# Two-layer graph kernel on one core: table steps moved later in layer 0's second chunk, and the first sort's last columns, row buffers and fetch rearranged

### What does this kernel compute?

```
h = relu(layernorm(x));  edge_index = [src, dst]           # x: 3125 x 256, 50000 edges
x = x + (segment_sum((h @ W0)[src] * edge_weight, dst) + b0)
h = relu(layernorm(x))
xt = einsum('ni,rio->rno', h, W1)                          # 8 relations
x = x + relu(segment_sum(xt[edge_type, dst], src) + b1)
```

### Which lines change?

Two parts of the program are edited.

In chunk 1 the table pieces move to later steps: on ACT and PE by one step, on DVE `rstd` and `shift` by two and `hT_lo` by four. `TAIL` grows by one.

In the first sort, from column 75 on (`MORE`), the second weight part is made by DVE, one multiplication for a group of five columns, in place of five ACT instructions. `stage0` gets two row buffers with a semaphore each. The fetch of `back` leaves SP's queue and is issued by POOL right after its 75 scatters. SP's loop over the 25 stores is written out.

```diff
-    TAIL = 27
+    TAIL = 28
+    MORE = 75
-        stage0 = sb_over("rows", "stage0", [P, D], f32, off=(2 + 2 * TU) * D * 4)
+        stage0 = sb_over("rows", "stage0", [P, 2, D], f32, off=(2 + 2 * TU) * D * 4)
...
-            with sp.Fori(0, NB) as b:
+            for b in range(NB):
                 sp.wait_ge(s_staged, b + 1)
-                sp.dma_start(table0[ds(b * P, P), :], stage0[:, :]).then_inc(s_stored0, 16)
-            sp.wait_ge(s_scat, 16 * CQ)
-            sp.wait_ge(s_h[0], 2)
-            sp.wait_ge(s_x1, 2)
-            sp.dma_start(back[:, :, :].rearrange("p t k -> p (t k)"), back_rows).then_inc(s_back, 16)
+                sp.dma_start(table0[b * P:(b + 1) * P, :], stage0[:, b % 2, :]).then_inc(s_stored0[b % 2], 16)
...
+            pool.wait_ge(s_scat, 16 * CQ)
+            pool.wait_ge(s_h[0], 2)
+            pool.wait_ge(s_x1, 2)
+            pool.dma_start(back[:, :, :].rearrange("p t k -> p (t k)"), back_rows).then_inc(s_back, 16)
-            pool.wait_ge(s_stored0, 16 * NB)
+            for k in range(2):
+                pool.wait_ge(s_stored0[k], (NB + 1 - k) // 2 * 16)
...
-                fields = {0: ((3, ew_part[1]), (4, ew_part[2])),
+                if s == 0:
+                    fields = ((4, ew_part[2]),) if cols >= MORE else ((3, ew_part[1]), (4, ew_part[2]))
...
-                        if b:
-                            act.wait_ge(s_stored0, b * 16)
-                        nc.scalar.activation(stage0[:, :], bank_t0(b), ACT.Copy).then_inc(s_staged, 1)
+                        if b > 1:
+                            act.wait_ge(s_stored0[b % 2], b // 2 * 16)
+                        nc.scalar.activation(stage0[:, b % 2, :], bank_t0(b), ACT.Copy).then_inc(s_staged, 1)
...
-                    if t == READY[k] + 9:
+                    if t == READY[k] + 10:
...
-                    if t == READY[k] + 14:
+                    if t == READY[k] + 15:
...
-                        if t == READY[k] + 20 + 2 * g:
+                        if t == READY[k] + 21 + 2 * g:
...
+                    if c >= MORE:
+                        V.tensor_tensor(into[3][:, r, :, :], places[:, r, :, :], over_places(ew16[1], c), ALU.mult)
...
-                    if t == READY[k] + LAG + 4:
+                    if t == READY[k] + LAG + 6:
...
-                    if t == READY[k] + LAG + 5:
+                    if t == READY[k] + LAG + 7:
...
-                    if t == READY[k] + 15:
+                    if t == READY[k] + 19:
...
-                    if t == READY[k] + 12:
+                    if t == READY[k] + 13:
...
-                    half = t - READY[k] - 17
+                    half = t - READY[k] - 18
```

More of the change, by code:

```diff
@@ L56, in gnn_kernel @@
     FIRST = [b * 9 // 2 for b in range(NB)]
-    assert CP % G == 0 and FIRST[-1] < CP
+    MORE = 75
+    assert CP % G == 0 and MORE % G == 0 and FIRST[-1] < CP
     READY = [(EP * CC + (P - 1) * NB) * (k + 1) // (NB * P) for k in range(NB)]
@@ L196, in gnn_kernel @@
         hT0 = sb_over("rows", "hT0", [P, TU, KC, P], f32, off=(2 + TU) * D * 4)
-        stage0 = sb_over("rows", "stage0", [P, D], f32, off=(2 + 2 * TU) * D * 4)
-        rest0 = (3 + 2 * TU) * D * 4
+        stage0 = sb_over("rows", "stage0", [P, 2, D], f32, off=(2 + 2 * TU) * D * 4)
+        rest0 = (4 + 2 * TU) * D * 4
         pay = sb_over("rows", "pay", [EP, CQ, 2], f32, off=rest0)
@@ L313, in gnn_kernel @@
         s_staged = sem("s_staged")
-        s_stored0 = sem("s_stored0")
+        s_stored0 = [sem(f"s_stored0_{k}") for k in range(2)]
         s_stored1 = [sem(f"s_stored1_{u}") for u in range(SG)]
@@ L460, in scaled_fields @@
                 act.wait_ge(s_ohp, group + (col0(s) // G + 1))
-                fields = {0: ((3, ew_part[1]), (4, ew_part[2])),
-                          1: ((2, ew_part[0]), (3, ew_part[1]), (4, ew_part[2])),
-                          2: ((0, hi32[0]), (1, lo32[0])),
-                          3: ((0, hi32[1]), (1, lo32[1]))}[s]
+                if s == 0:
+                    fields = ((4, ew_part[2]),) if cols >= MORE else ((3, ew_part[1]), (4, ew_part[2]))
+                elif s < CH:
+                    fields = ((2, ew_part[0]), (3, ew_part[1]), (4, ew_part[2]))
+                else:
+                    fields = ((0, hi32[s - CH]), (1, lo32[s - CH]))
                 places, into = ring_of(s)
```

### Where does the old version spend its time?

How to read it: one execution, slowest core, us unless ns; L and a number is a source line. 1 busy time by engine, 2 the same in 40 slices (tenths; PEclk the granted TensorE clock), 3 DMA queues, 4 the chain that set the end, 5 groups by cost and what they waited for, 6 DMA issues and landing times.

```text
span 1353.0 us, 25033 instructions
## 1 busy us (share of the span) xinstructions
PE 1026.3 (76%) x5291; PEld 738.2 (55%) x5291; DVE 1017.9 (75%) x3498; ACT 772.1 (57%) x2116; POOL 916.5 (68%) x919
## 2 busy tenths in 40 slices
PE   2588767778778857889899999677777667677766
PEld 2477656656566735667677777444444433333433
DVE  8899769999898898778687765777777765555554
ACT  4899948889788446767677753676766500000000
POOL 1587847777777677666566540777777777777775
PEclk9799979999999979999999999899999987877786
DMA  4011123333333654455556584333333334444442
GB/s 140 2 26 34 30 77 102 101 99 100 105 101 103 90 158 132 148 174 157 156 152 188 152 144 139 100 104 104 105 106 105 105 108 118 116 121 117 116 121 87
DMA packets 83474, 150.16 MB, mean 111 GB/s; under 512 B 18262, under 2 KB 56756, under 8 KB 83380
## 3 DMA queue, kind: packets, MB, share of 16 engines
q0 software_dynamic: 42336, 109.27, 31.1%
q1 hardware_dynamic: 41044, 39.77, 8.8%
HBM read 115.90 MB, written 32.99 MB: 110 GB/s over the span
## 4 chain that ended last, share of the span: by engine, by line
PE 31%; DVE 20%; issue 12%; POOL 11%; ACT 11%; DMA 10%; DVEq 3%; ACTq 0%; POOLq 0%; SPq 0%
POOL rows L428 11%; PE bank L1250 10%; DMA rows<-table,idx 8%; ACT oh_f L468 8%; PE bank L1269 8%; PE bank L1402 7%; PE bank L1241 5%; DVE x_sb L884 4%; DVE oh_m L869 3%; DVE oh_t L819 3%; DVE oh_p L809 2%; DVEq L876 1%; DMA x_sb<-in_x_dram 1%; DVE scan L637 1%; DVE oh_m L872 1%
## 5 line engine op out<-in xcount | busy, mean ns | idle before, releaser
L412 POOL DMA_INDIRECT rows<-table,idx_ring x440 | 437.2, 994 | 197.6 <-issue 118.3
L428 POOL DMA_INDIRECT rows<-table,idx x392 | 374.6, 956 | 163.3 <-issue 99.7
L1269 PE MATMUL bank<-rows,oh_m 128*128 x880 | 331.7, 480 | 138.9 <-DMA rows<-table,idx 64.5
L1250 PE MATMUL bank<-rows,oh_m 128*128 128x256 f32 x880 | 282.9, 407 | 113.1 <-DVE x_sb L884 111.7
L884 DVE TENSOR_TENSOR x_sb<-x_sb,bank 128x256 f32 x880 | 362.9, 412 | 7.4 <-PE bank L1269 5.2
L1241 PE MATMUL bank<-oh_t,oh_f 125*128 125x220 bf16 x2425 | 345.3, 261 | 13.8 <-ACT oh_f L468 10.0
L468 ACT ACTIVATE oh_f<-oh_p,ew_part 125x128 bf16<-125x128 f16 x850 | 324.8, 689 | 28.5 <-DVE oh_p L809 25.6
L1241 PEld LDWEIGHTS bank<-oh_t,oh_f 125*128 125x128 f16 (+1 forms) x2425 | 261.1, 118 | 100.4 <-ACT oh_f L468 16.4
L468 ACT ACTIVATE oh_f<-oh_p,hi 125x128 f16<-125x128 f16 x400 | 269.9, 675 | 79.6 <-DVE oh_p L809 79.5
L1269 PEld LDWEIGHTS bank<-rows,oh_m 128*128 128x128 f32 x880 | 159.0, 218 | 268.7 <-issue 260.9
L468 ACT ACTIVATE oh_f<-oh_p,lo 125x128 f16<-125x128 f16 x400 | 271.3, 678 | 0.0
(11 more groups left out here) (220 smaller groups left out, 750.1 us busy)
## 6 DMA issues: line engine op xcount, KB each, us to landing
table<-stage SPq DMA_DIRECT2D x100, 256.0 KB, 2.4
rows<-table,idx_ring POOLq DMA_INDIRECT x440, 2.9
rows<-table,idx POOLq DMA_INDIRECT x392, 2.8
table<-stage SPq DMA_DIRECT2D x25, 128.0 KB
x_sb<-in_x_dram SPq DMA_DIRECT2D x1, 3072.0 KB
out_dram<-done_first SPq DMA_DIRECT2D x20, 128.0 KB
w_sb<-in_L_gnn_weight_dram SPq DMA_DIRECT2D x2, 1024.0 KB, 15.6
scattered<-pay,place POOLq DMA_INDIRECT x75
```

The source lines that it names most:

```text
L412: pool.indirect_dma_start(out=rows[:, u, :], out_offset=None, in_=table0[:, :], in_offset=bass.IndirectOffsetOnAxis(ap=idx_ring[:, u:u + 1 ...
L428: pool.indirect_dma_start(out=rows1[:, g % RR, :], out_offset=None, in_=table1[:, :], in_offset=bass.IndirectOffsetOnAxis(ap=idx[s % 2][:, ...
L1250: TE.matmul(message_bank(u), oh_m[:, u % OR, :], rows[:, u, :], start=True, stop=True).then_inc(s_msg, 1)
L1269: TE.matmul(message_bank(u), oh_m[:, u % OR, :], rows1_flat[:, ds(slot, D)], start=True, stop=True).then_inc(s_msg, 1)
```

### How fast was the old version?

| piece for block k | engine, line | offset before |
|---|---|---|
| statistics `bn6`, `mv` | DVE L1077, L1080 | 4, 5 |
| square root `st_std` | ACT L546 | 6 |
| `rstd`, `shift` | DVE L1083, L1086 | 8, 9 |
| normalized rows `h_ring` | ACT L556 | 9 |
| two transposes to `transposed` | PE L1391 | 12 |
| copy `hT_hi` | ACT L562 | 14 |
| rest `hT_lo` = transposed - hT_hi | DVE L1092 | 15 |
| 24 matmuls `table_bank` <- hT_hi, hT_lo, W1 | PE L1402 | 17 to 24, three a step |
| four copies `stage1` | ACT L569 | 20, 22, 24, 26 |

### What happened to the run time?

Change in run time: -3.0%.

The changed kernel takes 1315.16 us (median; 1313.46 to 1315.78), the kernel before, run beside it, 1356.01 us (1352.87 to 1359.52): a ratio of 0.9696, 95% interval 0.9674 to 0.9719. The profiled execution took 1313.46 us, 41.3 less than the 1354.78 of before. The forecast was 1326 us in a range of 1314 to 1345. The direction and both mechanisms were right; the gain was some 13 us larger than forecast.

What follows compares the result with a forecast made beforehand. No engine bounds the whole; PE bounds chunk 1, starved by DVE's waits for ACT, and ACT's chain holds the first sort. 1354.8 - 22 (chunk 1) - 6.4 (first sort) = 1326.4, stated as 1326 us, range 1314 to 1345.

Steps and rivals of the forecast that it cites:

- I take four fifths: -22 us: Chunk 1: moving hT_lo and rstd later removes four fifths of 27.3 us of PE idle; ends 0 and -29.
- the clock's last hundredth: Chunk 1: PE's clock, granted at 0.99, may give back its last hundredth of 292 us, lowering 1317 to 1314.
- `rstd` moves by two steps: Chunk 1, DVE: rstd's two-step move gives 2.7 us against waits of 9.7 / 5 = 1.9 us, so they go.
- Cost nothing: Chunk 1: PE's first table matmul waits for hT_lo at no cost; PE's other work (0.43 + 0.19) covers DVE's 0.42 us.
- four steps are 5.4 us: Chunk 1: argument against PE itself waiting for hT_lo: four steps, 5.4 us, exceed the longest wait seen.
- One more tail step costs nothing: Tail of chunk 1: the added step only carries table matmuls that were inside the loop, so 0 us.
- -6.4 us: End of first sort: DVE goes on after back at 174.5 in place of 180.87; ends -2.3 and -8.8.
- 0.14 us for each operation: First sort: each 16-bit DVE operation delays POOL's scatters 0.14 us; ten more cost 1.4, last scatter starts at 169.0.
- Rival 2: First sort: the multiplications hold the scatters for their full 0.55 us; gain there 2.3, total 1330.5 us; chance 0.12.
- rival 3: Chunk 1: the waits only change their name, all 27 us return as PE waits on another engine; 1348.4 us; chance 0.11.
- rival 4: Chunk 1: slower, PE itself waits for hT_lo, 2.7 us in each of 25 blocks; about 1389 us; chance 0.05.
- Rival 1: Chunk 1: half the stalls come back because ACT's lateness is the cause; chunk 1 gains 8, total 1340 us; chance 0.19.

Runs made afterwards that it cites:

- the sort alone: The changed kernel with the table offsets and tail of before, so only the first sort's edits stay: 1349.37 us, ratio 0.9952.
- the six kernels: Six kernels, each the whole change less one or two of its three first-sort edits (fetch, multiplications, row buffers): medians from 1314.51 to 1317.10 us.

### Why was the prediction right, and where its sizes were off?

**What bounds chunk 1: right.** PE was the bound and DVE's waits the cause; with the waits gone PE is 98% busy.

**"I take four fifths: -22 us. The ends are 0 and -29": the term that was mis-sized.** Chunk 1 with its tail gave 33.1 us (-3.13 - 31.31 + 1.36), 11.1 more than I took and beyond the end that I had set. The fifth that I held back is not what failed; by the table above:

- PE's idle time from sum 246 to 439 fell by 24.4 us, from 29.1 to 4.8 (296.95 - 267.81 and 265.64 - 260.86; the first numbers stand in the rows below), 2.4 more than the 22. I took a fifth off for waits that return around the steps from 100 to 119. They do: of the 4.6 us that are left, 3.0 lie between 632 and 653 us, where DVE makes the sums 110 to 122 of the chunk.
- PE's busy time for the same matmuls fell by 7 us (267.8 to 260.9). I had treated the loss as idle time alone. The stalls also cost clock: PE's granted clock was 1.00 of 2.4 GHz in every stretch of 3 us of the changed kernel between 516 and 786 us, but not before. Two stretches of before, each behind a stall of PE, and the whole of sums 246 to 439:

```profile
605.90:609.20 3.30, 3.30 (x10) 2.29 (x11) 1.98 (x9) 0.60 (x1) 2.44 (x3) 0.54 0.55 168
662.50:665.80 3.30, 3.30 (x19) 2.66 (x19) 3.25 (x14) 1.72 (x5) 1.92 (x2) 1.00 0.38 104
529.82:826.77 296.95, 267.81 (x1380) 209.78 (x1379) 214.50 (x796) 200.62 (x535) 173.53 (x178) 0.99 0.57 157
```

  and the same sums in the changed kernel:

```profile
519.60:785.24 265.64, 260.86 (x1381) 209.06 (x1379) 213.80 (x795) 199.59 (x537) 176.82 (x181) 1.00 0.63 177
```

  Behind the stall of 1.97 us the clock fell to 0.54, close to the lower level of 1.2 GHz, for 3.3 us: PE made 10 matmuls in that time and 19 in the second stretch, as long, at 1.00. By stretches of 3 us, 554 to 560 (0.66, 0.77) and 605 to 611 (0.69, 0.74) lost 3 x (0.34 + 0.23 + 0.31 + 0.26) = 3.4 us. That is half of the 7. Another part is the message right behind a stall. PE in the kernel before, a message behind a stall and the next one in a run of work:

```profile
624.99 0.67 PE L1250 MATMUL bank<-rows,oh_m 128*128 128x256 f32 x2 [2.06 <-DVE x_sb L884]
...
626.17 0.39 PE L1402 MATMUL bank<-w_hi,hT_lo 128*128 128x512 f32 x1
626.40 0.59 PE L1250 MATMUL bank<-rows,oh_m 128*128 128x256 f32 x2
```

  Behind the stall the message's two matmuls take 0.08 us more (0.67 against 0.59), and they don't share the 0.16 us by which one in a run overlaps the matmul before it (626.17 + 0.39 - 626.40, by the profile's modelled ends). That is 0.24 us for each stall, and 15 fewer stalls of PE (22 before, six for the sum and one for `hT_lo` after) make an estimated 3.6 us; with the 3.4 of the clock, the 7. The runs agree on the clock's part: the trace of the sort alone has as much idle time as before and two more slow stretches, and is 3.5 us longer. The prediction had seen the 0.99 and used it only for the low end of the range; an average of 0.99 over 292 us hides two stretches at half speed.
- The window of 530 to 822 us began late: the first 27 sums of chunk 1 held one more stall of PE and one more such stretch (524 to 527, granted 0.54) and gave 3.1 us.
- Against that, the tail took 1.4 us longer. 2.4 + 7.0 + 3.1 - 1.4 = 11.1.

The forecast's own ends put the low end at 1317 us. The measured 1315.2 lies inside the range only by the 3 us added for the clock's last hundredth; that allowance was right in kind, as the clock gave back 3.4 us in these sums.

**"`rstd` moves by two steps, against waits of 9.7": right in kind, too small.** Without its move the change is 9.8 us slower, and the wait it avoids is 26.1 us, since `rstd` inherits what `hT_lo` leaves.

**"Cost nothing" for PE ahead of `hT_lo`: right,** 0.4 us once. But the argument leaned on the words "four steps are 5.4 us"; more likely it is PE's move from 17 to 18, as 17.3 us come back with `hT_lo` alone. That is argued and not shown, since ACT and `rstd` also stay behind in that kernel. `shift` costs ACT up to 1.7 us in a wait, where 1.3 was forecast, and ACT's other waits hide it. "One more tail step costs nothing" is nearly right, but the tail is not free: it takes 1.4 us longer in the change and only 0.2 to 0.4 longer with `hT_lo` at 16 or 17 (21.05 and 21.23 us against 20.87), which have the 28th step too. So the loss comes with the later `hT_lo`.

**The first sort, "-6.4 us": measured -8.1.** It lies within the ends that I gave (-2.3 and -8.8). Three terms were near: the sort closes at 168.35 (forecast near 168.5), the fetch from POOL takes 2.83 us (169.91 to 172.74; I took 3.1), the landing 2.79, counted from the last scatter's start (I took 2.4). The first was partly luck: DVE's last `oh_t`, forecast to move to about 167, ends at 165.4, and DVE then waits 2.6 us for the close. The wrong term is the scatters: "0.14 us for each operation, ten more cost 1.4 us, the last scatter starts at 169.0". It starts at 167.12, 0.43 us earlier than before. Groups of instructions of the changed kernel from 142 to 163 us, against rows 10:

```profile
L399 POOL DMA_INDIRECT scattered<-pay,place x14 | 17.9, 1275 | 4.3 <-issue 4.3
...
L824 DVE TENSOR_TENSOR oh_f<-oh_p,ew 125x640 bf16<-125x640 f16 x4 | 2.2, 550 | 0.0
```

With five multiplications in a group in place of four, a scatter takes 1275 ns in the mean, not more than 1402; over all 75 scatters the means are 1343 and 1349. The table of the six kernels tells it without the other edits: with the multiplications added, the last scatter starts at 167.12 in place of 167.06 (row buffers and fetch kept), at 167.04 in place of 167.20 (row buffers alone), and at 165.9 to 166.0 in place of 167.4 to 167.6 (one row buffer). So ten more operations never delayed the scatters by more than 0.06 us. In the timelines of the change and of before, scatters that overlap DVE's run of 16-bit operations last from 1.18 to 2.26 us. The longest, 1.9 us and more, start 0.3 to 0.7 us ahead of the run's first operation; most of those that start behind its middle take 1.18 to 1.23; and some that overlap none of these operations take up to 1.6. What a run costs depends on where the scatters fall, and why it does was not tested. The Trainium skill ("SBUF — State Buffer", section "Who interferes with whom") describes the contention as a lock between two instructions, whichever issues first; the trace has scatters that such a lock could have lengthened (2.0 us against 1.19) and others beside the same operations that are not, so it settles nothing about the lock. My step, a price for each operation, followed from neither rows nor page.

**The rivals.** Rival 2 (scatters held for the whole multiplications, 1330.5) fell by the row and the pairs above. Rivals 3 and 4 fell for the change; the kernel with `hT_lo` alone shows rival 3's result by rival 4's wait. Rival 1 (half comes back) fell: 4.6 us of 28.9 are left. Layer 1 kept its length, 505.3 and 504.2 us, as forecast.

### What carries over to other kernels?

A wait in an in-order queue is moved together with everything that consumes its result and with the next wait behind it: one piece moved alone gave 0 us, the same piece with its neighbours 32. Price a stall of TensorE by its idle time and by the slow stretch that can follow it, and look for low clock in stretches of a few us, not in the mean of a stage. Where several edits relieve the same end, measure them singly: here any two of three were enough, and then the path ran over POOL's scatters.

### What did the runs show that I had not expected?

- A stall of PE of 2 us can be followed by 3.3 us at about 1.2 GHz (granted 0.54 behind the stall of 1.97 us at 605.89), and need not be: behind that of 2.64 us at 662.46 the clock stayed at 1.00. What tells the two apart was not tested.
- The time from the end of the last scatter's issue to the fetch that waits for its landing varies: 1.42 us (fetch on SP, other edits kept), 1.60 (the change), 1.90 (one row buffer), 2.34 (all weights on ACT) and 3.62 (fetch alone). The row stores that SP issues in this time don't sort them: one in the change, two in the kernel with 2.34 us, none in that with 3.62. The cause stays open.
- The same fetch, from its issue to DVE's going on, took 2.83 us from POOL (the change) and 2.48 from SP (169.65 to 172.13), with all other edits kept. In the seven traces where DVE waits for POOL's fetch it takes 2.83 to 3.24 us, in the six with SP's 2.48 to 2.63. So the move to POOL costs 0.2 us or more here and pays only where it removes waiting behind other work.
